# First score pass: causal mask by VectorE in PSUM in place of TensorE, visits in another order, silu on ScalarE, layer norm in four pieces

## The diff under test

The mask of the first score pass was added by four TensorE matmuls per visit, ahead of the four score matmuls, which accumulated on top. Now the score matmuls write alone, and VectorE takes, in place in PSUM, the minimum of the four diagonal blocks and a constant tile, and then the row maximum over them. The visits go through i within each g, where they went through g within each i. The silu was a tanh on ScalarE and a VectorE operation; now it is one ScalarE activation, with loads of ScalarE's function table for silu and for exp once in each sequence. The first half of the layer norm (now a function `centre` in four pieces) leaves unit 1 for units 4 to 7, and GpSimd's root moves from unit 2 to unit 9. The constants for the mask change, and one less is loaded.

```diff
@@ -52,7 +52,7 @@
 AUX_FREED_BY = {"qk0": "logits", "qk1": "qk0", "qk2": "qk1", "qk3": "qk2", "cT": "qk3", "v01": "cT",
                 "v23": "v01", "qT01": "kT01", "qT23": "kT23"}
 
-MAXES = [(i, g) for i in range(NT) for g in range(NG)]
+MAXES = [(i, g) for g in range(NG) for i in range(NT)]
 NMAX = len(MAXES)
 LN_STEPS, RT_STEPS = 11, 6
 EXPS = NG * NT * 2
@@ -71,7 +71,8 @@
 
     slots = [(2, 0), (2, 1), (3, 0)] + [(e, 1) for e in range(3, UNITS - 1)]
     assert len(slots) == NMAX
-    gaps[1, 2].append("ln0 ahead")
+    for part in range(4):
+        gaps[4 + part, 2].append(f"ahead{part}")
     for k, where in enumerate(slots):
         gaps[where].append(k)
     gaps[UNITS - 1, 1] += ["m01", "m23"]
...
+AHEAD = ["ahead0", "ahead1", "ahead2", "ahead3"]
...
@@ -187,14 +188,13 @@
         aux_full, aux_out = sem("aux_full"), sem("aux_out")
         lg_full, lg_out, lg_exp, rt, c_done = (sem(n) for n in ("lg_full", "lg_out", "lg_exp", "rt", "c_done"))
         rope_ab, rope_done, v_done = sem("rope_ab"), sem("rope_done"), sem("v_done")
-        s1_full, max_done = sem("s1_full"), sem("max_done")
+        s1_full, s1_masked, max_done = sem("s1_full"), sem("s1_masked"), sem("max_done")
         xnT_copied = sem("xnT_copied")
         s2_full, exp_done, masked = sem("s2_full"), sem("exp_done"), sem("masked")
         pv_done, oT_out, o_full, orec_done, norm_done = (
             sem(n) for n in ("pv_done", "oT_out", "o_full", "orec_done", "norm_done"))
         mT_full, m_hi, mT_out = sem("mT_full"), sem("m_hi"), sem("mT_out")
-        g_full, u_full, tanh_done, silu_done, gu_done = (
-            sem(n) for n in ("g_full", "u_full", "tanh_done", "silu_done", "gu_done"))
+        g_full, u_full, silu_done, gu_done = (sem(n) for n in ("g_full", "u_full", "silu_done", "gu_done"))
         h_done, hi_done, lo_done, down_done = sem("h_done"), sem("hi_done"), sem("lo_done"), sem("down_done")
         out_taken = sem("out_taken")
 
...
@@ -340,7 +340,7 @@
                 for q in range(EARLY, EXPS):
                     causal(b, q)
                 for e in range(UNITS + 1):
-                    if ahead and e == 2:
+                    if ahead and e == 9:
                         root(b + 2)
                     if e < UNITS:
                         times_c(b, e)
@@ -428,13 +428,13 @@
                     act.wait_ge(o_full, NG * b + g)
                 act.activation(oT[:, :], OUT[:, g % 2, :], ACT.Copy).then_inc(oT_out, 1)
 
-            def tanh(b, e, more):
+            def silu(b, e, more):
                 if e == 0 and more:
                     act.wait_ge(rope_done, NT * (b + 2))
                 if e >= 4:
                     act.wait_ge(lo_done, UNITS * b + e - 3)
                 act.wait_ge(g_full, UNITS * b + e + 1)
-                act.activation(act4[:, e % 4, :], GATE, ACT.Tanh, scale=0.5 / WS).then_inc(tanh_done, 1)
+                act.activation(act4[:, e % 4, :], GATE, ACT.Silu, scale=1.0 / WS).then_inc(silu_done, 1)
 
             def high(b, e):
                 if e >= 4:
@@ -450,12 +450,15 @@
                     if more:
                         for name in STEP_FILLS[q]:
                             task(b + 1, name)
+                act.preload_act_table(ACT.Silu)
                 take_oT(b, NG - 2)
                 take_oT(b, NG - 1)
                 for e in range(UNITS + 1):
                     for gap in range(3):
                         if gap == 0 and e < UNITS:
-                            tanh(b, e, more)
+                            silu(b, e, more)
+                            if e == UNITS - 1 and more:
+                                act.preload_act_table(ACT.Exp)
                         if e == 1 and gap == 0:
                             act.wait_ge(xres_in, 16 * (b + 1))
                             for k in range(KD):
@@ -499,13 +503,17 @@
 
         @block.vector
         def _(dve):
-            def layernorm(n, part):
+            def centre(n, part):
+
                 k = LN_STEPS * n
-                if part == 0:
-                    dve.wait_ge(x_in, 16 * (n + 1))
-                    for t in range(NT):
+                if part < 2:
+                    if part == 0:
+                        dve.wait_ge(x_in, 16 * (n + 1))
+                    for t in range(2 * part, 2 * part + 2):
                         last = dve.bn_stats(st6[:, 0, t, :], xn[:, t, :])
-                    last.then_inc(ln, 1)
+                    if part == 1:
+                        last.then_inc(ln, 1)
+                elif part == 2:
                     m, v = (st6[:, 0, :, :].rearrange("p t (o c) -> p t o c", o=2)[:, :, :, c] for c in (1, 2))
                     dve.wait_ge(ln, k + 1)
                     dve.tensor_tensor(msum[:, :], m[:, :, 0], m[:, :, 1], ALU.add)
@@ -518,12 +526,19 @@
                     dve.wait_ge(ln, k + 3)
                     dve.scalar_tensor_tensor(out=vtot[:, :], in0=mdif2[:, :], scalar=D / 4.0, in1=vsum[:, :],
                                              op0=ALU.mult, op1=ALU.add).then_inc(ln, 1)
+                else:
                     for t in range(NT):
                         dve.tensor_scalar(xn[:, t, :], xn[:, t, :], mean16[:, t:t + 1], None, ALU.subtract)
                     dve.wait_ge(ln, k + 4)
                     dve.tensor_scalar(var16[:, :], vtot[:, :], 1.0 / D, None, ALU.mult).then_inc(ln, 1)
                     dve.wait_ge(ln, k + 5)
                     dve.tensor_scalar(vare16[:, :], var16[:, :], LN_EPS, None, ALU.add).then_inc(ln, 1)
+
+            def layernorm(n, part):
+                k = LN_STEPS * n
+                if part == 0:
+                    for piece in range(4):
+                        centre(n, piece)
                 else:
                     dve.wait_ge(ln_pow, 2 * n + 1)
                     dve.reciprocal(rstd[:, :], std16[:, :]).then_inc(ln, 1)
@@ -579,7 +594,10 @@
             def row_max(n, k):
 
                 i, g = MAXES[k]
+                diag = max_banks(n, k)[:, :, P * i:P * (i + 1)]
                 dve.wait_ge(s1_full, NMAX * n + k + 1)
+                dve.tensor_tensor(diag, diag, below[:, :].unsqueeze(1).to_broadcast([P, 4, P]), ALU.min).then_inc(s1_masked, 1)
+                dve.wait_ge(s1_masked, NMAX * n + k + 1)
                 dve.tensor_reduce(qkpad[:, i, 4 * g:4 * g + 4, HD], max_banks(n, k)[:, :, 0:P * (i + 1)],
                                   AX_X, ALU.max).then_inc(max_done, 1)
 
@@ -605,17 +623,11 @@
                                   orec[:, :].rearrange("p (t h) -> p t h", h=4).unsqueeze(3).to_broadcast([P, NT, 4, HD]),
                                   ALU.mult).then_inc(norm_done, 1)
 
-            def silu(b, e):
-                a = act4[:, e % 4, :]
-                dve.wait_ge(tanh_done, UNITS * b + e + 1)
-                dve.scalar_tensor_tensor(out=a, in0=a, scalar=1.0, in1=GATE, op0=ALU.add,
-                                         op1=ALU.mult).then_inc(silu_done, 1)
-
             def times_up(b, e):
                 a = act4[:, e % 4, :]
                 dve.wait_ge(u_full, UNITS * b + e + 1)
                 dve.wait_ge(silu_done, UNITS * b + e + 1)
-                dve.scalar_tensor_tensor(out=a, in0=UP, scalar=0.5 * HS / (WS * WS), in1=a, op0=ALU.mult,
+                dve.scalar_tensor_tensor(out=a, in0=UP, scalar=HS / WS, in1=a, op0=ALU.mult,
                                          op1=ALU.mult).then_inc(gu_done, 1)
 
             def take_xnT(n):
@@ -639,15 +651,14 @@
                                 dve.scalar_tensor_tensor(out=mlo[:, k, :], in0=aux[:, k, :], scalar=HS, in1=mhi[:, k, :],
                                                          op0=ALU.mult, op1=ALU.subtract).then_inc(mT_out, 1)
                         if gap == 1:
-                            silu(b, e)
                             if e == 0:
                                 normalise(b, NG - 1)
                             times_up(b, e)
                         if more:
                             for name in FILLS[e, gap]:
-                                if name == "ln0 ahead":
+                                if name in AHEAD:
                                     if ahead:
-                                        layernorm(b + 2, 0)
+                                        centre(b + 2, int(name[5]))
                                 else:
                                     task(b + 1, name)
                 if more:
@@ -761,11 +772,9 @@
                 if k >= ahead:
                     pe.wait_ge(max_done, NMAX * n + k - ahead + 1)
                 for r in range(4):
-                    mm(to[:, r, P * i:P * (i + 1)], idbig[:, :], above[:, :], start=True, stop=False, skip_group_check=True)
-                for r in range(4):
                     rows = slice(32 * r, 32 * r + HD)
                     last = mm(to[:, r, 0:P * (i + 1)], qT[rows, g, i * P:(i + 1) * P], kT[rows, g, 0:P * (i + 1)],
-                              start=False, stop=True, skip_group_check=True)
```

(17 more changed lines are left out.)

## What the kernel has to compute

```python
xn = _layernorm(x)
# attention, per head of 16 columns, rope on q and k
score = Q @ K.T / sqrt(dim)                       # dim = 256, so / 16
score = score - 1e10 * (1.0 - tril(ones))
attn = softmax(score) @ V
attn_out = merged @ ow
# feed-forward
scores = sigmoid(_l2norm(xn) @ _l2norm(gate_w).T)
topk_scores, topk_idx = top_k(scores, 8)          # combine weights: scores over their sum
g = einsum('nd,edh->neh', xn, w_gate)
u = einsum('nd,edh->neh', xn, w_up)
y = einsum('neh,ehd->ned', silu(g) * u, w_down)
ffn = sum_e(combine * y) + silu(xn @ sw_gate) * (xn @ sw_up) @ sw_down
return x + attn_out + ffn
```

## Baseline

| | before |
|---|---|
| time, median of 3 runs | 843.84 us (843.55 to 849.18) |
| profiled execution | 844.45 us, span 842.7 us |
| granted TensorE clock, mean over the span | 0.958 |
| busy: TensorE / weight loads | 764.9 / 426.3 us (91% / 51%) |
| busy: VectorE | 576.7 us (68%) |
| busy: ScalarE | 457.3 us (54%) |
| busy: GpSimd | 489.7 us (58%) |
| chain that ended last | TensorE 68%, VectorE 11%, ScalarE 10%, issue 8%, GpSimd 3% |

### One profiled run, no edit

The page is one execution under the profiler, slowest core; times in us unless marked ns, Lnnn a source line. Parts: engine busy times, 40 slices in busy tenths (PEclk is TensorE's granted clock), DMA queues, the critical chain, the costliest instruction groups (busy, mean ns, idle before and its releaser), DMA issues.

```text
span 842.7 us, 17310 instructions
## 1 busy us (share of the span) xinstructions
PE 764.9 (91%) x6338; PEld 426.3 (51%) x6338; DVE 576.7 (68%) x1022; ACT 457.3 (54%) x719; POOL 489.7 (58%) x562
## 2 busy tenths in 40 slices
PE   3655989999999989999899989999899999998997
PEld 0421356645566356554566356653566456652564
DVE  5691577966789666966789666876779656850443
ACT  2694743398235953388334963378433982357432
POOL 4167346664666546664666636664466646664575
PEclk9855799999999999999999999999999999998999
DMA  8604111120121102120112102220111201211000
GB/s 212 185 1 173 42 31 70 58 94 2 50 98 52 51 0 100 50 100 2 50 50 100 51 0 70 80 77 24 49 51 56 81 2 50 100 57 32 1 1 26
DMA packets 25482, 50.05 MB, mean 59 GB/s; under 512 B 2912, under 2 KB 19184, under 8 KB 21360
## 3 DMA queue, kind: packets, MB, share of 16 engines
q1 hardware_dynamic: 25456, 49.73, 17.5%
HBM read 45.27 MB, written 4.46 MB: 59 GB/s over the span
## 4 chain that ended last, share of the span: by engine, by line
PE 68%; DVE 11%; ACT 10%; issue 8%; POOL 3%; ACTq 0%; DMA 0%; DVEq 0%; POOLq 0%
PE psum L855 20%; PE psum L839 13%; PE psum L847 12%; PE psum L806 7%; ACT probs L422 5%; PE psum L792 4%; DVE qkpad L583 3%; PE psum L767 3%; PE psum L764 3%; PE psum L818 2%; DVE act L611 2%; PE psum L730 1%; DVE st L507 1%; POOL act L332 1%; ACT oT L429 1%
## 5 line engine op out<-in xcount | busy, mean ns | idle before, releaser
L332 POOL TENSOR_TENSOR act<-act,cbc 128x512 f32<-128x512 f32 x136 | 172.4, 1268 | 208.9 <-DVE act L618 208.9
L437 ACT ACTIVATE act<-psum 128x512 f32<-128x512 f32 x136 | 81.2, 597 | 294.3 <-PE psum L839 294.2
L583 DVE TENSOR_REDUCE qkpad<-psum 128x4 f16<-128x512 f32 (+3 forms) x128 | 189.6, 1489 | 13.9 <-PE psum L767 13.8
L855 PE MATMUL psum<-wd,hhi 128*128 128x256 f16 x1088 | 186.6, 274 | 1.3 <-POOL hlo L336 1.3
L422 ACT ACTIVATE probs<-psum 128x1024 f32<-128x1024 f32 (+3 forms) x256 | 169.6, 709 | 28.5 <-PE psum L792 24.2
L323 POOL TENSOR_SCALAR_AFFINE_SELECT probs<-probs 128x256 f32<-128x256 f32 x256 | 116.8, 473 | 80.7 <-ACT probs L422 78.2
L336 POOL TENSOR_TENSOR hlo<-act,hhi 128x512 f16<-128x512 f32 x136 | 157.2, 1156 | 8.7 <-ACT hhi L443 8.7
L611 DVE SCALAR_TENSOR_TENSOR act<-act,psum 128x512 f32<-128x512 f32 x136 | 93.2, 686 | 88.4 <-ACT act L437 87.9
L855 PE MATMUL psum<-wd,hlo 128*128 128x256 f16 x544 | 148.3, 273 | 0.0
L839 PE MATMUL psum<-xnT,wg 128*128 128x512 f16 x544 | 139.9, 380 | 4.9 <-DVE act L611 4.6
L847 PE MATMUL psum<-xnT,wu 128*128 128x512 f16 x544 | 140.6, 381 | 0.0
(11 more groups left out here) (102 smaller groups left out, 707.1 us busy)
## 6 DMA issues: line engine op xcount, KB each, us to landing
cbc<-c_scratch SPq DMA_DIRECT2D x32, 1024.0 KB, 4.7
out_y<-mT SPq DMA_DIRECT2D x16, 256.0 KB, 2.3
xn<-in_L_attn_x SPq DMA_DIRECT2D x8, 256.0 KB, 3.3
cbc<-in_L_ffn_w_down SPq DMA_DIRECT2D x1, 2048.0 KB, 9.9
xres<-in_L_attn_x SPq DMA_DIRECT2D x8, 256.0 KB, 2.9
c_scratch<-cT SPq DMA_DIRECT2D x8, 32.0 KB, 1.6
qkvw<-in_L_attn_qw SPq DMA_DIRECT2D x1, 128.0 KB, 2.6
qkvw<-in_L_attn_kw SPq DMA_DIRECT2D x1, 128.0 KB, 2.5
```

What stands on the lines that cost most here:

```text
L332: pool.tensor_tensor(a, a, cbc[:, e, :], ALU.mult).then_inc(h_done, 1)
L583: dve.tensor_reduce(qkpad[:, i, 4 * g:4 * g + 4, HD], max_banks(n, k)[:, :, 0:P * (i + 1)], AX_X, ALU.max).then_inc(max_done, 1)
L855: last = mm(out_t[t], h[:, e % 4, tok], wd[:, part, e, :], start=False, stop=(e == UNITS - 1 and h is hlo), skip_group_check=True)
```

## Measured

New time over old: 1.0159, so slower.

| | before | after |
|---|---|---|
| time, median of 4 runs each | 843.69 us (841.03 to 849.18) | 858.75 us (857.23 to 861.06) |
| ratio | 1 | 1.0159 (95% interval 1.0096 to 1.0221) |
| span of the profiled execution | 842.7 us | 855.4 us |
| busy: TensorE / VectorE | 764.9 / 576.7 us | 735.5 / 561.7 us |
| busy: ScalarE / GpSimd | 457.3 / 489.7 us | 475.0 / 490.4 us |

A forecast was written before the change was run, and what follows sets the result against it. It took TensorE to bound the units, with VectorE nearly as full. 843.8 us plus 10.5 ahead of the loop and 20 in the loop summed to 874, of which it held 872 us, range 856 to 885.

The forecast's parts named there:

- slower was right: Whole kernel: slower by over 1% had a chance of 0.88, within 1% 0.09, faster by over 1% 0.03.
- the chain ahead of the loop: Ahead of the loop: sixteen VectorE minima of 0.69 us, 11.0 us, less about 0.5 us of exposed mask matmuls: +10.5 us.
- the failed step: In the loop: +3 us for each of six sequences, +2 us for the seventh, nothing for the last: +20 us.
- the last sequence, put down as even: Last sequence: no change in time, counted as nothing in the +20 us.
- VectorE leaves no room in the units: Loop units: VectorE's longest stays at 3.67 us, so 0.22 us of mask matmuls isn't regained; layer norm returns without slack.
- Units 2 and 3: Four visits there: 3.2 + 2.8 = 6.0 us more on VectorE, less 1.4 us of silus, against some 4 us freed.
- The table loads: ScalarE in each sequence: one 1.28 us load ahead of the copies that TensorE awaits, the other hidden.
- The clock: Behind units 2 and 3 in the loop: the prediction has no term for slower TensorE matmuls.
- The strongest way to the other side: Light visits absorb layer norm and long visits; TensorE keeps 3.5 us in seven sequences: 839 us; no separate chance given.

## Review

### Why the prediction was wrong: slower was right, but the loop's loss was sized at more than twice what it is

Before the change the kernel took 843.7 us, after it 858.8. The prediction was 872 us (range 856 to 885): a chain longer by 10.5 us ahead of the loop and 20 us more in the loop, a sum of 874 of which it held 872. The spans of the two traces differ by 12.7 us: 7.3 ahead of the first mark (the split of the first sequence's merged heads), 7.5 in the loop, less 2.1 at the end.

**The main cause of the measured loss is the order of the visits.** With everything else of the change in place and the visits alone put back in the old order, the kernel took 844.7 us, 0.9985 of before (interval 0.9944 to 1.0026). In the new order the visits of units 2 and 3 have one, two, three and four blocks instead of one each, and all of them use the same PSUM banks, so TensorE waits for each maximum: 3.4 us of stalls (0.57, 1.20 and 1.64) instead of 1.9 us. By unit 4 that is 1.9 us, 0.4 of it for the longer score matmuls themselves. In five of seven sequences TensorE's granted clock then falls, to 0.65 on average over four microseconds, and twelve down matmuls take 2.67 us instead of 1.42; these sequences take 98.3 to 98.9 us (94.0 for the one without a layer norm), against 96.8 us without the dip and 95.8 us in the old order, where no sequence has one. Over the seven intervals the order costs 16.3 us, 9.0 of it with the dips. In three traces with the new order 18 of 21 sequences have a dip, with the old order none of seven, and before one of seven; what decides between a dip and none behind the same stalls is not shown. Whether the new order would cost as much without the minima was not tried.

**The silent balance.** The order cost 15.4 us of span, and the other parts of the change nearly cancel: with the old order the span was 840.0 us against 842.7. Against before, its first mark came 8.1 us later, its seven intervals were 8.8 us shorter in sum, and the part behind the last mark 2.1 us shorter, as there the silu no longer goes through VectorE.

**Right: the chain ahead of the loop.** The prediction had sixteen minima of 0.69 us, less a little exposed mask work, as +10.5 us. GpSimd's split of the down weights, which waits for that chain, started 10.3 us later. **Missed there:** 3.0 us of it came back by the first mark. TensorE works at half speed at the start of the first attention, which begins at about 74 us before and 85 us after; the granted clock rose at 93.5 us before and at 92.2 us after, so the later start had less of the slow stretch. That this is where the 3.0 us came from is read from the two traces and not tested. In the changed kernel the two matmuls of a q and k projection go from 0.96 to 0.55 us:

```profile
90.29 0.96 PE psum L741 x2
...
92.65 0.55 PE psum L741 x2
```

The end of that slow stretch varies: by the matmuls' durations it lay at about 90 to 94 us in five traces and at 115 us in one. With the first sequence's mask put back on TensorE the span fell by 5.0 us and the median to 853.2, not by 10.3 us.

**Wrong, the failed step: +3 us for each of six sequences and +2 us for the seventh.** Measured were +0.2 us in two sequences without a dip and +1.8 to +2.3 us in three with one; in a fourth, before had a dip too, and +0.4 us was left; the seventh cost +0.4 us. That is 7.5 us instead of 20. And the last sequence, put down as even, gained 2.1 us. Four terms of that sum were off (the times below are between the starts of times-up, the product of the gate and up results, in two units):

- *VectorE leaves no room in the units: the largest miss.* The prediction said that the 0.22 us of mask matmuls would not come back, as the longest VectorE unit stays at 3.67 us, and that the layer norm would cost its time again in units 4 to 7. But only one unit in four has that length in the new order. From unit 4 to unit 16 the changed kernel took 41.8 us and before 43.7, with the layer norm in it. The seventh sequence, which has no layer norm to do, took 41.4: the layer norm costs 0.4 us there, as VectorE has waits for TensorE to fill (over the whole run it is idle for 79.1 us ahead of times-up, until the up product's matmuls are done).
- *Units 2 and 3.* The longer visits were put at 3.2 us, the minima less two silus at 1.4 us, and the layer norm's leaving at 4 us the other way. Measured were 1.9 us for the order, 0.1 us for the minima less the silus (from unit 1 to unit 4 the kernel with the old order took 11.7 us, and the seventh sequence before, which has no layer norm, 11.6), and 1.6 us for the layer norm (13.2 less 11.6). Together that is 0.4 us, near the 0.6 us of the prediction, by errors that cancel.
- *The table loads.* One was to be on the path with 1.28 us and the other hidden. Both are on the chain. From unit 16 to unit 1 of the next sequence before took 39.7 us and the changed kernel 41.4; with a tanh in place of the silu and no loads it took 39.8. So the loads cost 1.6 us a sequence, all of the growth of that stretch but 0.1 us. This term was too small.
- *The clock.* The prediction counted the stalls of units 2 and 3 alone and nothing for the slow matmuls behind them, which cost 1.6 to 2.1 us more in each of five sequences.

The errors have both signs: the first outweighs the others. The strongest way to the other side, light visits that absorb the long ones and the layer norm, did come true in part: units 4 to 16 are 1.9 us shorter. What it left out were the stalls ahead of them.

On the table loads the Trainium skill's page "ScalarE: Activation LUTs", in "What ACT_TABLE_LOAD costs", gives about 1283 ns for the load and about 1380 ns more for a drain. The trace agrees with the first (1.28 us). It shows no second part: in the changed kernel a load at 501.40 us starts 0.02 us after the exp before it ended, and the copy behind it starts at 502.69 us.

### What to carry to other kernels

When work units of unequal size are woven into a fixed frame, look at the tightest spot of the frame first: four short units that fit between few matmuls are worth more there than an even mix, and one line that reorders them moved this kernel by 14 us. A stall of the matrix engine can cost twice, once as idle time and once as slow matmuls behind it (here 1.9 us, and up to 2.1 us more), so a stall in the trace is to be priced with the stretch that follows it. And work moved off the busiest engine has to be followed to the stages that were not bound by that engine, such as the preparation ahead of a loop.

### What the runs showed of the hardware

- The matmuls tell TensorE's speed, and the granted clock does not always: in the run without table loads the rows say 1.00 for the whole first attention, while the projection's two matmuls take 0.97 us until 115 us, and 0.55 us at full speed. On this the Trainium skill's page "TensorE: Matmul & The Clock Gate" says, in "Part 1: The HAM clock gate", that the gate's records have been observed to be unreliable; the case bears it out.
- Identical loop code took 96.6 us or 100.5 to 105.9 us a pass. With the first sequence's mask alone moved to VectorE, which takes 64 matmuls out of the code ahead of the loop, TensorE stood for 3.3 to 3.7 us at the turn of each pass and ran at half speed behind it, and an instruction queue brought nine packets of 16 KB in each pass (66 in all), where in the other five kernels it brought 12 or 13 in all, and none between 181 and 761 us, the loop's later passes. That the stall is the wait for these instructions is inferred from their times; why the edit brings it about is open.
